# Where the loads of an attention kernel are issued: x blocks from ScalarE, item halves behind a count of key blocks

**Trace summary.** The page is one execution under the profiler, slowest core; times in us unless marked ns, Lnnn a source line. Parts: engine busy times, 40 slices in busy tenths (PEclk is TensorE's granted clock), DMA queues, the critical chain, the costliest instruction groups (busy, mean ns, idle before and its releaser), DMA issues.

```text
span 393.3 us, 5795 instructions; the slowest of 8 cores (391.1 to 393.3 us)
## 1 busy us (share of the span) xinstructions
PE 377.7 (96%) x1737; PEld 271.6 (69%) x1737; DVE 276.8 (70%) x1048; ACT 242.5 (62%) x692; POOL 61.0 (16%) x82
## 2 busy tenths in 40 slices
PE   7999999999999999999999999999999999999970
PEld 4988887688875888884888857886886894333330
DVE  2388887787897598898589894898689887322233
ACT  2277878567784678777487774778586674022232
POOL 4056123223221232300000001000000000331000
PEclk9899999999999999999999999999999999999995
DMA  7993955445568455574536528192522799999918
GB/s 185 320 337 111 320 216 213 143 182 213 215 197 282 165 213 213 137 297 164 222 102 247 202 92 284 65 330 99 227 102 105 261 315 318 334 332 329 350 29 326
DMA packets 18128, 86.45 MB, mean 220 GB/s; under 512 B 4752, under 2 KB 5680, under 8 KB 9008
## 3 DMA queue, kind: packets, MB, share of 16 engines
q1 hardware_dynamic: 15504, 81.19, 58.3%
q0 software_dynamic: 1584, 3.23, 2.9%
q10 hardware_dynamic: 1008, 1.66, 1.4%
HBM read 81.26 MB, written 4.81 MB: 219 GB/s over the span
## 4 chain that ended last, share of the span: by engine, by line
PE 95%; DMA 2%; DVE 1%; ACT 0%; issue 0%; DVEq 0%
PE k_ps L879 68%; PE logit_ps L938 21%; PE k_ps L903 2%; DMA ue_raw<-ue_l 2%; PE score_ps L921 1%; DVE logits L853 1%; PE score_ps L949 0%; PE logit_ps L949 0%; ACT logits L630 0%; PE logit_ps L958 0%; DVEq L99 0%; PE score_ps L992 0%; ACT chunk_factor L634 0%; DVE row_rec L849 0%; DVE factor_times_sum L846 0%
## 5 line engine op out<-in xcount | busy, mean ns | idle before, releaser
L563 ACT ACTIVATE k_ps<-k_ps,q_t 128x200 f32<-128x200 f32 (+20 forms) x348 | 100.7, 353 | 30.0 <-PE k_ps L879 29.7
L702 DVE SCALAR_TENSOR_TENSOR weighted<-k_ps,cat_ve,weighted 128x512 f32<-128x512 f32 (+3 forms) x78 | 56.8, 728 | 52.1 <-ACT weighted L573 39.1
L938 PE MATMUL logit_ps<-items,cat_ve 128*64 128x512 f32 (+1 forms) x416 | 85.6, 568 | 0.0
L718 DVE CUSTOM_DVE_ANT_0 x<-x,attn 128x200 f32<-128x200 f32 (+16 forms) x336 | 82.0, 307 | 0.0
L879 PE MATMUL k_ps<-x_hi_other,ue_hi 128*128 128x512 f32 (+2 forms) x196 | 75.7, 386 | 0.0
L879 PE MATMUL k_ps<-x_lo_other,ue_hi 128*128 128x512 f32 (+2 forms) x196 | 75.4, 385 | 0.0
L879 PE MATMUL k_ps<-x_hi_other,ue_lo 128*128 128x512 f32 (+2 forms) x196 | 75.4, 385 | 0.0
L879 PE MATMUL k_ps<-x_hi_now,ue_hi 128*128 128x512 f32 x192 | 75.4, 393 | 0.0
L879 PE MATMUL k_ps<-x_lo_now,ue_hi 128*128 128x512 f32 x192 | 74.8, 390 | 0.0
L879 PE MATMUL k_ps<-x_hi_now,ue_lo 128*128 128x512 f32 x192 | 74.8, 390 | 0.0
L938 PEld LDWEIGHTS logit_ps<-items,cat_ve 128*64 128x64 f32 x416 | 28.4, 137 | 53.1 <-issue 52.6
(11 more groups left out here) (121 smaller groups left out, 397.7 us busy)
## 6 DMA issues: line engine op xcount, KB each, us to landing
items<-items_l SPq DMA_DIRECT2D x48, 1024.0 KB, 10.0
x<-x_l SPq DMA_DIRECT2D x22, 1024.0 KB, 6.3
probs_out<-logits SPq DMA_DIRECT2D x7, 256.0 KB, 4.1
mask_bias<-logits POOLq DMA_DIRECT2D x1, 1562.5 KB, 11.7
mask_now<-mask_bias POOLq DMA_DIRECT2D x12, 128.0 KB, 6.4
we_raw<-we_l SPq DMA_DIRECT2D x4, 256.0 KB, 9.1
x<-x_second_l SPq DMA_DIRECT2D x2, 512.0 KB, 10.4
items<-items_end SPq DMA_DIRECT2D x4, 212.0 KB, 23.8
```

Of the source, the lines that this page charges most:

```text
L563: made = nc.scalar.activation(th[:, m, cols], th[:, m, cols], ACT.Tanh, bias=q_t[:, m, row:row + 1])
L702: nc.vector.scalar_tensor_tensor(w, th[:, m, cols], ve[:, m:m + 1], w, ALU.mult, ALU.add).then_inc(weighted_made, 1)
L718: made = nc.vector.tensor_tensor_reduce(xs, xs, attn_of(t)[:, cols], 1.0, 0.0, ALU.mult, ALU.add, pooled)
L938: made = nc.tensor.matmul(logit_ps[side * B:(side + 1) * B, bank, 0:w], cat[:, half * KT + k], items[slot][:, k, side, 0:w], start=(opens ...
```

**Old kernel.**

| what | value |
|---|---|
| profiled execution, its own time | 395.14 us |
| its span (slowest core, core 6); all cores | 393.3 us; 391.1 to 393.3 us |
| granted TensorE clock, mean of each core | 0.983 to 0.987 |
| busy: TensorE, VectorE, ScalarE | 377.7 us (96%), 276.8 us (70%), 242.5 us (62%) |
| chain that ended last: TensorE's share | 95% |
| TensorE's waits listed from 20 us to 379 us | none |
| x block of 1,024 KB: issue to landing, median | 6.3 us |
| item half of 1,024 KB: issue to landing, median | 10.0 us |
| DMA busy share, 330 to 370 us | 0.99 to 1.00 |

**Task.**

```python
B, S, H = (512, 200, 512); ITEMS, HIST = (12500, 50)
q = last_memory @ We.T
k = jnp.einsum('bsh,ih->bsi', all_memory, Ue)
score = jnp.einsum('bsh,h->bs', jnp.tanh(q[:, None, :] + k), Ve[0])
attn = jax.nn.softmax(score, axis=1)
ctx = jnp.einsum('bs,bsh->bh', attn, all_memory)
logits = jnp.concatenate([ctx, last_memory], axis=1) @ item_matrix_transpose
logits = logits.at[rows, mask].set(-1e9)      # mask: 50 items of each row
return jax.nn.softmax(logits, axis=1)
```

**Patch.** The x blocks from the fifth on are issued by ScalarE, in step t for block t+2, between `lower_weighted(t - 1)` and the first half of `split_x(t + 1)`, behind the same wait on the pooled contexts as before. SyncE's queue then holds only item halves, and each waits for a number of finished key blocks (`keys_made`) of its own; before, they had only the wait for their slot. The begin of a half, in steps, is a whole number now.

```diff
             for t in range(2, X_SLOTS):
-                load_x(t)
-
-            queue = [(t - X_SLOTS + 1.9, load_x, (t,)) for t in range(X_SLOTS, STEPS)]
+                sp.dma_start(x[t][:], x_l[t - 2]).then_inc(x_loaded[t], 16)
+            queue = []
             for n in range(EARLY + RING - 1):
-                begin = max(1.4 * n, step_of[n - RING] + 1.3 if n >= RING else 0)
-                queue += [(begin, load_items, (n, (0,))), (begin + 1, load_items, (n, (1,)))]
-            for _, load, what in sorted(queue, key=lambda entry: entry[0]):
-                load(*what)
+                begin = max((7 * n) // 5, step_of[n - RING] + 1 if n >= RING else 0)
+                queue += [(begin, n, 0), (begin + (n < EARLY + 2), n, 1)]
+            for begin, n, part in sorted(queue):
+                if begin > 0:
+                    sp.wait_ge(keys_made, begin * KT)
+                load_items(n, (part,))
...
+            def load_x(t):
+                act.wait_ge(ctx_made, segments_before[t - X_SLOTS + 1])
...
+                    act.dma_start(x[t % X_SLOTS][:], x_l[t - 2]).then_inc(x_loaded[t % X_SLOTS], 16)
             for t in range(1, STEPS - 1):
                 lower_weighted(t - 1)
+                if X_SLOTS <= t + 2 < STEPS:
+                    load_x(t + 2)
                 split_x(t + 1, 0)
                 split_folded(t - 1)
                 split_x(t + 1, 1)
```

More of the change, by code:

```diff
@@ L306, in _ @@
         def _(sp):
[L307 to L316, removed]
             def load_items(n, parts=range(2)):
@@ L597, in _ @@
                 tanh(0, m)
+            def load_x(t):
+                act.wait_ge(ctx_made, segments_before[t - X_SLOTS + 1])
+                if t == STEPS - 1:
+                    act.dma_start(x_end[:], x_end_l).then_inc(x_loaded[t % X_SLOTS], 16)
+                elif t == STEPS - 2:
+                    act.dma_start(x_near[:], x_near_l).then_inc(x_loaded[t % X_SLOTS], 16)
+                else:
+                    act.dma_start(x[t % X_SLOTS][:], x_l[t - 2]).then_inc(x_loaded[t % X_SLOTS], 16)
             for t in range(1, STEPS - 1):
                 lower_weighted(t - 1)
+                if X_SLOTS <= t + 2 < STEPS:
+                    load_x(t + 2)
                 split_x(t + 1, 0)
```

**Effect.** The kernel now needs 2.1% more time.

The changed kernel takes 402.87 us (median of 6 runs) where the kernel before takes 394.28 us (median of the 6 runs beside it). Without two of the first and one of the second, which took over 414 us, the medians are 402.5 and 394.2 us: the change costs 8.4 us. The ratio is 1.021, 95% interval 1.018 to 1.023, so it is slower beyond the noise, but the interval doesn't say whether by more than 2%. In every experiment, and in the kernel before beside it, the cores of the first die (0 to 3) were in a slower state, with a median granted clock of 0.88 to 0.90, so they set the whole-chip times at 422 to 432 us and hide the effect, and the kernels are told apart by cores 4 to 7 (0.93 to 0.97) and by their traces.

A forecast was written before the change was run, and what follows sets the result against it. The prediction took TensorE to set the time, with nothing on its path moved by ScalarE's added wait and issue. It summed 395.5 plus 0.5 to 396 us, 8 in 10 between 393.5 and 401 us.

The forecast's parts named there:

- TensorE bounds the kernel, and the transfers have room: Where the change acts, TensorE holds 95% of the chain of waits; x blocks land 6.3 us after issue, read about 11.
- The rounding starts 1.35 us later, VectorE's low part of the scores 1.0 us later: ScalarE waits for the context until 149.49, issues 0.33 us, rounds at about 149.9, not 148.55; VectorE's low part follows 1.0 later.
- The loop's slack: Loop of ScalarE and VectorE: each step adds 0.9 us, against a slack of 1.3 us of waiting for keys.
- Nothing on the path moves in this step: In the step read, scores' low part ends near 152.9, first weighing near 155.2; TensorE wants them at 153.93 and 156.9.
- the product at 153.93: Time at which the prediction had TensorE want the low part of the scores, leaving 1.0 us after its end near 152.9.
- A few stalls, 0 to 3 us in all: TensorE's allowance for steps where the slack is smaller and the loop of ScalarE and VectorE slips: 0 to 3 us.
- 0.5 us out of that range: Term that the whole-kernel sum added to 395.5 us, giving 396 us.
- base of 395.5 us: Starting time of the whole-kernel sum, to which 0.5 us was added for 396 us.
- The strongest way to the other side, 405 us: Slack mostly in item-product steps; others slip beyond TensorE's 1.0 us: 22 x 0.4 = 9 us; slower by over 2%: 0.09.

**Why the prediction was wrong.**

The main cause of the 8.4 us is the place of the load in ScalarE's stream. It waits there for VectorE's pooling and then issues, ahead of the first rounding of x. That makes the loop of ScalarE and VectorE 12.5 us long in steps where it took 11.7 us, while TensorE's step is 11.13 us. TensorE then stalls ahead of score products (the one product a step that turns the weighted keys into scores), for 6.4 us in 8 waits, and ten score products cost 0.24 us more each. With only that wait and a small issue added to the kernel before, and no real transfer moved, the time from the first to the 23rd score product's weight load (the stretch of the keys, about 30 to 310 us) was 286.9 to 287.3 us against 278.7 before, at full clock, with 6.0 us of stalls on one core; the changed kernel takes 286.5 to 287.5 us there. With the changed kernel's load moved behind the second rounding, cores 4 to 7 took 399.2 us against 398.9 of the kernel before, with no stall.

Point by point:

- **TensorE bounds the kernel, and the transfers have room.** Right. The key products kept their 10.9 us a step, the moved blocks landed in 5.8 us, and the new pacing of the items alone, with all loads still on SyncE, brought no stall.
- **The rounding starts 1.35 us later, VectorE's low part of the scores 1.0 us later.** Right in kind and nearly in size. The loop grew from 11.7 to 12.5 us, so by 0.8 us; the prediction had 0.9. About 0.35 us of it come with the wait alone and 0.45 us more with the issue behind it. VectorE idled 0.96 us for the later rounding in the step shown.
- **The loop's slack "is 29.7 / 23 = 1.3 us of waiting for keys", so a further 0.9 us is absorbed.** This step failed. It divided ScalarE's waits for keys over the whole span by their number, and took the result for room in each step. The 23 waits don't lie in 23 steps: one stands at 20.8 us, and the other 22 follow the six stretches in which TensorE multiplies items, three or four behind each, as here (start us, us, engine, line, operation, [idle before <-releaser]):

```profile
126.26 1.11 ACT L563 ACTIVATE k_ps<-k_ps,q_t 128x80 f32<-128x80 f32 x4 [3.37 <-PE k_ps L879]
128.98 1.11 ACT L563 ACTIVATE k_ps<-k_ps,q_t 128x80 f32<-128x80 f32 x4 [1.61 <-PE k_ps L879]
131.71 1.12 ACT L563 ACTIVATE k_ps<-k_ps,q_t 128x80 f32<-128x80 f32 x4 [1.01 <-PE k_ps L879]
134.67 1.11 ACT L563 ACTIVATE k_ps<-k_ps,q_t 128x80 f32<-128x80 f32 x4 [0.62 <-PE k_ps L879]
```

  In the other steps ScalarE lists no wait for keys at all, so what is added to the loop there isn't absorbed by ScalarE. All that stands between it and TensorE is how early the low part of the scores is ready. The kernel before shows that this margin already shrinks: here are, first, the starts of VectorE's low part of the scores, and then TensorE's weight load of the score product, in three steps that follow one another (start us, us, engine, line, operation):

```profile
88.20 0.69 DVE L685 TENSOR_TENSOR score_parts<-weighted,score_parts 64x512 fp32r<-64x512 f32 x1
99.94 0.69 DVE L685 TENSOR_TENSOR score_parts<-weighted,score_parts 64x512 fp32r<-64x512 f32 x1
111.58 0.69 DVE L685 TENSOR_TENSOR score_parts<-weighted,score_parts 64x512 fp32r<-64x512 f32 x1
```

```profile
90.66 0.19 PEld L921 LDWEIGHTS score_ps<-score_parts,ones 128*128 128x128 f32 x1
101.79 0.19 PEld L921 LDWEIGHTS score_ps<-score_parts,ones 128*128 128x128 f32 x1
112.91 0.19 PEld L921 LDWEIGHTS score_ps<-score_parts,ones 128*128 128x128 f32 x1
```

  The margins, weight load less the end of the low part, are 90.66 - 88.89 = 1.77, then 1.16, then 0.64 us. VectorE comes round in 11.7 us here and TensorE in 11.13, so the kernel before already loses 0.5 to 0.6 us of margin in each of these steps. Not every step is as long: the next took 10.87 us, but the mean of the three is 11.42 us, still above 11.13. The item products, behind steps 4, 8, 13, 17, 20 and 22 (7.02 us in the long ones), give the margin back. Its lowest value was 0.09 us (low part done at 164.57, weight load at 164.66 us), where a fold took 1.34 us in place of 0.68.
- **"Nothing on the path moves in this step."** This failed too, by the same reading. The step was read by itself, with the margin that it had before; but what each step since the last item products slips comes on top. TensorE also wants the low part earlier than the prediction had it: its weight load waits for it (in the changed kernel it starts 0.06 us behind the low part's end), not the product at 153.93. The weight load that ends this step, before and changed:

```profile
153.53 0.19 PEld L921 LDWEIGHTS score_ps<-score_parts,ones 128*128 128x128 f32 x1
```

```profile
156.09 0.19 PEld L925 LDWEIGHTS score_ps<-score_parts,ones 128*128 128x128 f32 x1 [0.33 <-issue]
```

  The margin there was 153.53 - 151.90 = 1.63 us and is 0.06 us in the changed kernel; the step before it had lost 1.1 us already (1.43 to 0.37 us). Ahead of the six item products the kernel before had margins of 1.37, 0.64, 0.19, 0.57, 1.55 and 1.82 us, so the steps to read are all those between two item products. The same rows of the changed kernel:

```profile
89.55 0.68 DVE L689 TENSOR_TENSOR score_parts<-weighted,score_parts 64x512 fp32r<-64x512 f32 x1
102.06 0.69 DVE L689 TENSOR_TENSOR score_parts<-weighted,score_parts 64x512 fp32r<-64x512 f32 x1
114.53 0.69 DVE L689 TENSOR_TENSOR score_parts<-weighted,score_parts 64x512 fp32r<-64x512 f32 x1
```

```profile
90.96 0.19 PEld L925 LDWEIGHTS score_ps<-score_parts,ones 128*128 128x128 f32 x1
102.81 0.19 PEld L925 LDWEIGHTS score_ps<-score_parts,ones 128*128 128x128 f32 x1 [0.76 <-issue]
115.29 0.19 PEld L925 LDWEIGHTS score_ps<-score_parts,ones 128*128 128x128 f32 x1 [1.48 <-issue]
```

  The margins are 0.73, 0.06 and 0.07 us, where they were 1.77, 1.16 and 0.64. In the first step the 1.0 us is absorbed, as forecast; in the second what is left of the margin runs out; and in the third TensorE pays 12.48 - 11.13 = 1.35 us.
- **"A few stalls, 0 to 3 us in all."** The term that came out too small: 6.4 us of stalls and 2.4 us in the products behind them. The second part was not in the sum at all, and the sum took 0.5 us out of that range, for which it gives no reason. Its base of 395.5 us was 1.3 us above the kernel before as measured beside the change.
- **The strongest way to the other side, 405 us**, had the mechanism: the slack lies in the steps with item products, and a slip adds up in the others. Its chance of 0.09 was too low; the 23 waits and the three margins above would have raised it. Its size is in part luck: it says some 0.5 us a step and multiplies 0.4 by 22, and the loss came in ten steps, of 0.3 to 1.7 us each.

The Trainium skill, page "DMA: Bandwidth & Descriptors", section "Anatomy of one DMA — SWDGE (gpsimd) path", says that any wait for a semaphore happens on the sequencer that issues the transfer, before it is dispatched. The trace agrees: on SyncE that wait held up only other loads, on ScalarE it left the engine idle for 2.03 us in the step shown. The same page's section "Issuing engines are not separate DMA queues" says that starting transfers from several engines saves only the sequencer's time for the start. The trace agrees in that the landings hardly moved (5.8 against 6.3 us, 9.9 against 10.0 us), so there was little to gain by the move.

What stays open: the time of the variants on a whole chip at full clock, and why the wait by itself cost 1.6 us on one core and 4.2 us on another in the stretch of the keys. That wait and issue ahead of the rounding make the stalls, and that their cost is that of the change to within 1 us, is shown; that nothing else adds some tenths of a microsecond is not.

**What to carry to other kernels.**

Before work is put ahead of an instruction on an engine that runs beside the bounding one, read the margin between its result and the bounding engine's use of it in several steps that follow one another: a margin that shrinks from step to step means that the loop is the longer one there, and then what is added to it is paid in full once the margin is gone. A sum of idle time divided by its count doesn't show this; look first in which steps the waits lie. A transfer that must wait for another engine's work belongs on a queue with nothing urgent behind it, or at a place in the stream where its wait is already over; here, a few instructions further down.

**What the runs showed of the hardware.**

- An issue on ScalarE cost nothing beside a running instruction, and did behind a wait. Without a wait the 0.33 us issue ran from 95.12 beside a copy of 0.63 us, and the next instruction started at 95.77, 0.03 us behind the copy's end. Behind a wait the next instruction started 0.44 to 0.46 us after the issue did (99.27 to 99.71 us, 98.10 to 98.56 us), and the loop grew by 0.45 us.
- A stall of TensorE cost more than the gap: the score product behind one took 0.47 us in place of 0.23 us, at a granted clock that stayed at 1.00 in those stretches.
- Where TensorE was clocked lower, the same fault cost less. With the wait and a small issue added to the kernel before, cores with a mean granted clock of 0.970 to 0.975 took 405.7 us (median of 22 spans) against 396.8 us (6 spans) of the kernel before, 8.9 us more; at 0.925 to 0.935 they took 414.2 us (6 spans) against 411.3 us (16 spans), 2.9 us more. The loop of the other two engines does not slow down with TensorE: with the same wait and issue, on a core with a granted clock of 0.88 between 150 and 180 us, it took 172.81 - 160.24 = 12.57 us, but TensorE's weight loads for the score products stood 11.76 us apart (162.13 to 173.89 us) and still found a margin of 0.39 us.
